# Spreading the normings over 24 pairs of transfers, moving the clears of spare rows, and reordering the last chunk's product, fold and loads

**Trace summary.** One profiled execution on the slowest core, in us unless ns is written; L12 is line 12 of the kernel. 1 busy time (PEld: TensorE's weight loads), 2 busy tenths in 40 slices (PEclk: granted clock), 3 DMA queues, 4 the chain that ended last, 5 costly groups with the idle time before them and its releaser, 6 DMA issues. The chain is left out here.

```text
span 956.8 us, 20229 instructions
## 1 busy us (share of the span) xinstructions
PE 778.2 (81%) x5351; PEld 661.2 (69%) x5351; DVE 620.5 (65%) x2116; ACT 427.0 (45%) x1152; POOL 490.8 (51%) x566
## 2 busy tenths in 40 slices
PE   1599988847888888949978979389999999998960
PEld 1233333236788888838867868379999999987960
DVE  3378998765677777533655556547767777777754
ACT  1224323135666666537744443234444444444433
POOL 0111111114777777956188884057777754455543
PEclk9899999978899999959999898579999999999985
DMA  4200000030000000001011111044333322344436
GB/s 113 80 23 23 25 18 0 1 106 12 2 1 1 2 1 2 1 0 40 26 46 46 46 48 37 0 105 102 86 86 87 85 79 66 84 125 131 117 111 220
DMA packets 59895, 52.27 MB, mean 55 GB/s; under 512 B 9532, under 2 KB 53140, under 8 KB 59796
## 3 DMA queue, kind: packets, MB, share of 16 engines
q1 hardware_dynamic: 45920, 31.76, 12.5%
q0 software_dynamic: 8448, 17.45, 5.4%
q10 hardware_dynamic: 5428, 1.85, 0.8%
HBM read 28.34 MB, written 22.69 MB: 53 GB/s over the span
## 5 line engine op out<-in xcount | busy, mean ns | idle before, releaser
L1850 POOL DMA_INDIRECT mixed<-yt,sidx x136 | 130.8, 962 | 104.2 <-ACT yt L1971 67.6
L1244 POOL DMA_INDIRECT xs<-hx,didx x128 | 124.9, 976 | 81.5 <-POOLq L1335 33.6
L1920 PE MATMUL bank<-w2T,hmt 128*128 (+1 forms) x816 | 115.3, 278 | 0.8 <-DVE hmt L2001 0.8
L597 DVE TENSOR_TENSOR res<-bank,norm 128x512 f32<-128x512 f32 x144 | 95.1, 685 | 24.2 <-PE bank L427 22.5
L1920 PEld LDWEIGHTS bank<-w2T,hmt 128*128 128x128 f32 (+1 forms) x816 | 103.5, 194 | 1.1 <-issue 1.0
L1995 DVE TENSOR_TENSOR hm<-bank,sl 128x342 f32<-128x342 f32 x136 | 69.9, 514 | 42.9 <-ACT sl L1945 34.0
L496 POOL TENSOR_TENSOR redu<-redu_full,redu 32x512 fp32r<-32x512 f32 x16 | 20.2, 1276 | 150.6 <-ACT redu L470 150.6
L1971 ACT ACTIVATE yt<-bank 128x128 f32<-128x128 f32 x136 | 37.8, 278 | 132.7 <-PE bank L1920 131.6
L427 PE MATMUL bank<-redu,w_taps 128*128 128x512 f32 x144 | 64.2, 486 | 14.6 <-DVE res L597 13.6
L427 PEld LDWEIGHTS bank<-redu,w_taps 128*128 128x128 f32 x144 | 25.3, 193 | 73.4 <-DVE res L597 44.9
L1945 ACT ACTIVATE sl<-bank 128x342 f32<-128x342 f32 x136 | 62.2, 457 | 19.6 <-PE bank L1905 7.2
(11 more groups left out here) (302 smaller groups left out, 2087.8 us busy)
## 6 DMA issues: line engine op xcount, KB each, us to landing
xg<-xs SPq DMA_DIRECT2D x136, 65.0 KB
res<-mixed SPq DMA_DIRECT2D x16, 512.0 KB, 4.5
stage<-in_x SPq DMA_DIRECT2D x8, 512.0 KB, 4.1
out<-tok SPq DMA_DIRECT2D x10, 256.0 KB, 4.8
mixed<-yt,sidx POOLq DMA_INDIRECT x136
xs<-hx,didx POOLq DMA_INDIRECT x128, 2.3
out<-tok ACTq DMA_DIRECT2D x6, 256.0 KB, 2.6
res<-in_L_ffn_w SPq DMA_DIRECT2D x1, 1364.0 KB, 6.5
```

What stands on the lines that cost most here:

```text
L597: dve.tensor_tensor(prod[t].rearrange("p (h w) -> p h w", w=SIDE), tapb[g % TB][:, :].rearrange("p (h w) -> p h w", w=SIDE), norm[s][:, 16 ...
L1244: pool.indirect_dma_start(xs, bass.IndirectOffsetOnAxis(didx[b % NX][:, j, k:k + 1], 0), hx[b % NX][:, j, :], None).then_inc(dispatched[b ...
L1850: pool.indirect_dma_start(mixed, bass.IndirectOffsetOnAxis(sidx[n % RY][:, :], 0), yt[n % RY][:, :], None).then_inc(scattered[n % RY], 16)
L1920: ins = pe.matmul(yb[n % 2][:, 0:P], hmt[n % 2][0:m, k, :], w2T[0:m, c], start=(k == 0), stop=(k == len(HT) - 1))
```

**Timings so far.**

| what | value |
|---|---|
| time, median of 3 runs | 962.01 us (960.85 to 962.4) |
| the profiled execution | 958.57 us, its span 956.8 us |
| PE busy | 778.2 us (81%) |
| DVE busy | 620.5 us (65%) |
| POOL busy | 490.8 us (51%) |
| ACT busy | 427.0 us (45%) |
| mean granted clock of PE | 0.921 |

**Computes.**

```python
x = x + conv(group_norm(x))
t = tokens(x)
t = t + attn_mlp(layer_norm(t))        # ends with m = gelu(h2 @ W1.T + b1) @ W2.T + b2, h2 = layer_norm(...), x + m
t = t + moe(layer_norm(t))
# moe: logits = flat @ router_w.T; top 2 of 8 experts; gates = normalized softmax of the two
#      y_e = (silu(flat @ w1[e].T) * (flat @ w3[e].T)) @ w2[e].T; out = sum of gate_e * y_e
```

**Change tried.** On POOL the 32 normings of chunks 8 to 15 are spread over the first 24 pairs of transfers and stand ahead of their pair; before they stood behind their pair, over 32. Among the 16 pairs after those, POOL clears `spare`, one expert's 128 columns behind every second pair, and writes its last two columns at the end; before DVE did this in three instructions. In the last chunk's step PE multiplies down before it turns the rows of routing 6, and DVE does the residual and the fold ahead of `top(6)`; before both came one step later or at the step's end. DVE's wait for the last norming moves behind the table. `LOAD_AT`, the slot at which SyncE begins the loads of `mixed`, is five slots earlier.

```diff
--- before.py
+++ after.py
@@ -1421,6 +1421,8 @@
                         has = has_of(n)
                         route = route_of[n] if n in route_of else None
                         mine = W_STEPS[n] if n in W_STEPS else []
+                        if n == CHUNKS - 1:
+                            down(n)
                         for g in mine[:1]:
                             turn_weights(g)
                         if has(1):
@@ -1447,7 +1449,7 @@
                             logits(2 * route + 1)
                         if n in rank_of:
                             ranks(rank_of[n])
-                        if has(0):
+                        if has(0) and n < CHUNKS - 1:
                             down(n)
 
                     def table():
@@ -1555,7 +1557,7 @@
                         w(pool, "w_out", g + 1)
                         pool.tensor_tensor(low, WHOLES[g % len(WHOLES)], dst.bitcast(F32), ALU.subtract).then_inc(S["w_low"], 1)
 
-                    AHEAD = 8
+                    AHEAD, NORM_PAIRS = 8, 24
 
                     def norm(m, j):
                         if j == 0:
@@ -1571,16 +1573,26 @@
                         for g in W_STEPS[m - 3] if m - 3 < 3 else []:
                             if g < 2 * EXPERTS:
                                 weights_low(g)
+
+                    def normed(pairs):
+                        return min((CHUNKS - AHEAD) * CT, pairs * (CHUNKS - AHEAD) * CT // NORM_PAIRS)
+
                     for b in range(FIRST):
                         w(pool, "hx_ready", 2 * b + 2)
                         w(pool, "names", b + 1)
                         w(pool, "placed_", b + 1)
                         for j in range(BT):
+                            q = b * BT + j
+                            for t in range(normed(q), normed(q + 1)):
+                                norm(AHEAD + t // CT, t % CT)
                             for k in range(2):
                                 dispatch(pool, b, j, k)
-                            m = AHEAD + 2 * b + j // CT
-                            if m < CHUNKS:
-                                norm(m, j % CT)
+
+                            if q >= NORM_PAIRS and (q - NORM_PAIRS) % 2 == 0:
+                                pool.memset(spare[:, (q - NORM_PAIRS) // 2, 0:P], 0.0)
+
+                    pool.memset(spare[:, :, P + 1:ROW], -1.0)
+                    pool.tensor_copy(spare[:, :, P], cst[:, C_SPARE:C_SPARE + EXPERTS])
 
                 @block.vector
                 def _(dve):
@@ -1685,14 +1697,18 @@
 
                     def step(n):
                         has = has_of(n)
-                        if has(-1):
+                        if has(-1) and n < CHUNKS:
                             residual(n - 1)
-                        if n in fold_of:
+                        if n in fold_of and n < CHUNKS:
                             fold(fold_of[n])
                         if has(2):
                             low(n + 2)
                         if n in rank_of:
                             spot(rank_of[n])
+                        if n == CHUNKS - 1:
+
+                            residual(n)
+                            fold(fold_of[n + 1])
                         if n in route_of:
                             top(route_of[n])
 
@@ -1731,14 +1747,10 @@
 
                     for n in range(STEP0, STEPS - 2):
                         step(n)
-
-                    w(dve, "ht_ready", CHUNKS)
-                    dve.memset(spare[:, :, 0:P], 0.0)
-                    dve.memset(spare[:, :, P + 1:ROW], -1.0)
-                    dve.tensor_copy(spare[:, :, P], cst[:, C_SPARE:C_SPARE + EXPERTS])
                     step(STEPS - 2)
                     table()
 
+                    w(dve, "ht_ready", CHUNKS)
                     dve.tensor_tensor(ex[:, :, :], best[:, :, :], best[:, :, 0:1].to_broadcast([P, TILES, EXPERTS]),
                                       ALU.subtract).then_inc(S["over"], 1)
                     step(STEPS - 1)
@@ -1780,7 +1792,7 @@
             FULL = FIRST * BT * 2 + EXPERTS
             EARLY = FIRST * BT // CT
             ADD_AT = SLOTS - EARLY * CT
-            LOAD_AT = ADD_AT + 7
+            LOAD_AT = ADD_AT + 2
             remaining = [(b, j, k) for b in range(FIRST, BATCH) for j in range(BT) for k in range(2)]
 
             def w(eng, name, n):
```

**Effect.** Change in run time: -3.9%.

The changed kernel takes 923.05 us (922.18 to 924.44, 8 runs); in the same comparison the kernel before takes 960.99 us. The ratio is 0.9613, with a 95% interval from 0.9595 to 0.9631: about 37 us less by the ratio (the two medians differ by 37.9 us).

The account below looks back on a forecast made before the run. The prediction took POOL's normings to hold PE back in the MLP and late chunk loads to hold DVE and ACT in the expert loop. 11 + 2.5 + 12 = 25.5 us off 962.0 gave 937 us, between 928 and 948.

Parts of the forecast that it names:

- POOL limits the MLP, and three pairs for a chunk end that: MLP: POOL's four normings and pairs take 11.7 us a chunk; with three pairs 9.2 us, PE stops waiting on POOL.
- the normings are out some 20 us sooner: MLP, POOL: with the normings over 24 pairs, all of them finish some 20 us sooner.
- Of those waits 11 us would be gained, other waits taking the rest over: MLP: of PE's 20.7 us waiting for normed input, 11 us gained; up-product and routing waits take over some.
- The reorder gives 2.5 us: MLP's end: last chunk's product and fold ahead of routing 6 start the last rows earlier; rank 6 leaves about 2.5 us.
- POOL is idle at the end, so the clears lie off the path: MLP's end: the clears of spare rows move to POOL, said to be idle there, and cost nothing.
- Five slots of lead for the loads give 12 of 16 us: Expert loop from slot 96: loads issued five slots sooner end DVE's and ACT's waits, gaining 12 of 16 us.
- DVE's own limit: Expert loop: DVE, busy 30 of 41 us at 17 slots, nears its limit at full pace, so 12 of 16 us.
- The tail stays: After slot 136: the tail's time stays as it was.
- The strongest way to the other side: Stores delay tile loads 2 us in each of ten chunks, PE's wait moves to image buffers: about 966 us; slower 0.02.

**Why the time fell further than predicted.**

Predicted were 25.5 us less, measured about 37. The main cause of the gain is the pace of POOL's normings, and it is also what the prediction counted too low: 11 us for the MLP where 27.6 us came. With the normings alone spread over 24 pairs the kernel took 936.6 us against 960.4 us, 24 of the 37 us; with the loads of finished results alone begun five slots earlier it took 948.9 us, another 11 us; with the reorder of the last chunk alone 958.3 us, within the uncertainty of no change (ratio 0.9957 to 1.0009). These parts need not add up exactly: with the normings alone the kernel was 26.7 us ahead at the first result of a slot, and lost 3.1 us in an expert loop of unchanged code, for a reason that stays open.

**POOL limits the MLP, and three pairs for a chunk end that.** Right. Before, the chunks follow each other at 11.8 us, POOL's four normings and four pairs; after, at 8.8 us, and the seven waits for normed tiles, 20.7 us in total, are one of 1.3 us. The forecast that the normings are out some 20 us sooner was right too: the last came 22.7 us sooner, and PE's turn of the last chunk with it.

**Of those waits 11 us would be gained, other waits taking the rest over.** This is the step that failed. The prediction had the normings 20 us sooner and then kept 11 us, because the up-product would wait for the split and the routing for its logits instead; no row gave that deduction. No such waits came: PE's whole time without work in the stretch went from 17.6 to 1.9 us. Up to the last gelu the gain was 27.6 us (585.9 to 558.3), more than all of the waits. Its two parts are:

- 22.7 us up to the turn of chunk 15. I took no bound from PE's own work. The row that gives it, PE's busy time, was available, but it holds work at a lowered clock: 600 matmuls took 89.3 us at a mean clock of 0.89, and take 77.4 us at 1.00. Behind the three waits of 4.0 us the clock fell to 1.2 GHz (mean 0.66, 0.50 and 0.50 over 5 us behind each), so that the work there ran slow; as long as POOL set the pace this hid part of what POOL cost, since PE filled with slow work what would have been more waiting. Without the waits PE does a chunk in 8.8 us.
- 4.9 us from there to the last gelu, 16.5 us before and 11.6 after. Behind the last wait PE ran at the lower clock (0.72 from 569 to 587 us), and nothing behind POOL's last norming hides that. With PE kept busy by idle turns in its waits, and nothing else changed, the turn of chunk 15 came no sooner, and the last gelu 5.2 us sooner. So the clock is not what set the pace, but a cost beside it that the prediction left out.

The Trainium skill (TensorE: Matmul & The Clock Gate, section "HAM oscillation — how this bites in real kernels") describes this pattern: a wait that comes back each round lets PE's clock fall, and the next round starts slow. This trace agrees in part: the mean clock is 0.89 with the waits and 1.00 without, but it fell behind three of the seven waits only, the longest.

**The reorder gives 2.5 us.** Right where PE, DVE and ACT end the block: alone it moved the turn of the last rows 2.0 us forward, with rank 6 giving back 1.5 of 3.5 us, as forecast. In the changed kernel it is worth nothing, because the block's end there is POOL's. With the reorder taken out of the changed kernel, the block's end stayed at 168.2 us behind the first gelu, against 168.5 us, and the time was 924.1 us against 923.1, with overlapping intervals.

**POOL is idle at the end, so the clears lie off the path.** Wrong, because of the gain itself. POOL's queue is flushed at 596 to 597 us before and after alike; before, the other engines came at 622 us, and now they come 4 us ahead of POOL. The MLP's block ends at POOL's flush, and the clears stand in front of it. They are only a small part of it: with them back on DVE the end came 1.3 us sooner in the trace, the time was 921.8 us, too close to tell apart, and POOL was still last. With the normings alone changed, and no clears on POOL, it was last too, 1.4 us behind ACT. Waiting for POOL is why the stretch from the last gelu to the end of the block grew by 2.6 us instead of shrinking by the reorder's 2 us.

**Five slots of lead for the loads give 12 of 16 us.** Right: 10.6 us in the trace, and the loop alone, changed in nothing but this, went from 294.1 to 283.7 us. The pace stays under that of the slots without adding (288 and 302 matmuls in 41 us against 323). The prediction gave DVE's own limit as the reason; DVE is busy for up to 35.65 of 41 us, but PE counts 39.5 and 40.3 us there, and no run shows which of them holds the pace.

**The tail stays.** Right: 28.6 and 28.9 us.

**The strongest way to the other side,** SyncE held up by its stores and PE's wait moved to the image buffers, did not come: behind the first slots PE waits for no tile load in either kernel, and the loads alone gave their 11 us. (The wait for the first tile grew from 5.8 to 10.0 us because PE is there earlier; its turn starts 3.4 to 3.5 us behind the end of the block in both.) The 966 us named for this way were not worked out: ten chunks at 2 us are 20 us more, and 966 us comes out only if the 16 us of waits are gained at the same time.

The sum 11 + 2.5 + 12 should have read 27.6 (up to the last gelu) - 2.6 (from there to the end of the block) + 0.9 (to the first result of a slot) + 10.6 (the slots) - 0.3 (the tail) = 36.2 us of span.

**What to carry to other kernels.**

When one engine's pace holds PE back, the gain of lifting it is not a share of PE's waits: take PE's busy time in the stretch, rescale it by the granted clock to full speed, and compare that with the slower engine's pace. Here that is 89.3 x 0.89 = 79.5 us, and the stretch then took 79.3 us, while POOL, with three pairs for a chunk, was done just in time for the last one. Then look at which engine finishes the block once the others are sooner; here the engine that had been relieved of nothing, POOL with its transfers and its flush, took over the end and made another part of the change worthless. A large transfer that other engines wait for in step with a loop wants more lead than its landing time: with one slot (2 us) of lead for loads that land 4.5 us after their issue in the median, ten loads cost the loop 11 us, and five slots more gave them back.

**What the runs showed of the hardware.**

POOL's flush at the end of a block lasted 6.6 to 6.7 us beyond its last instruction, for example 589.5 to 596.2 us before, 590.5 to 597.0 after, 589.5 to 596.0 with the clears back on DVE. In all of these it follows indirect transfers (in the changed kernel with two small instructions behind them); which part of the flush they cause was not tried.

A small instruction on DVE can take as long as an addition on POOL. Timeline of the changed kernel:

```profile
833.71 1.30 POOL L1872 TENSOR_TENSOR tok<-tok,res 128x512 f32<-128x512 f32 x1
833.77 1.26 DVE L2054 SCALAR_TENSOR_TENSOR sidx<-xg,expert_f 128x1 uint32<-128x1 f32 x1
...
836.37 0.20 DVE L2054 SCALAR_TENSOR_TENSOR sidx<-xg,expert_f 128x1 uint32<-128x1 f32 x1
```

The index of 128x1 takes 0.20 us by itself and 1.26 us when it starts inside POOL's addition, and ends with it. At each of the nine additions inside the changed kernel's loop, about one in four slots, such an index takes 1.26 to 1.73 us and ends with POOL's addition, also the two that started just ahead of it. In the kernel before, the same stretching falls on an index or on an addition of DVE. So about 1 us of DVE goes this way in every fourth slot, and may be part of why the adding slots stay slower than the others; no run changed it. The Trainium skill (SBUF — State Buffer, section "Who interferes with whom") has a rule for it: the two engines share one pair of ports under an exclusive lock, and a DVE instruction with two inputs in SBUF contends with a POOL instruction that reads SBUF. The index takes both of its inputs from `xg`, and these rows agree with the rule.
